# Hypergraph attention opening: gate, node rows and projected rows beside the coefficients' chain, counts moved, first passes ahead of the coefficients

## What was changed

For pair 0 alone, each engine goes through the steps in a new order (`FIRST`). The rows of h, both gate halves and the second half of the projected rows are written to `ps_b`; the gate and the projected rows come between the coefficients' steps, with new waits that follow from the banks. The turning of the coefficients (steps 50 and 52) comes after the other steps, on ScalarE behind the first turn's Relu and Exp. The counts of tiles 4 and 5 are at other steps; those of tiles 6 and 7 come after the first two shifts, and the sum of all counts after turn 2. The degree matmuls come at step 32 and not 24. `ones` has a tile of its own.

```diff
-        ones = elu1[0][:, 0:P]
+        ones_tile = sb("h_ones", [P, P])
+        ones = ones_tile[:, :]
+        def rows_bank(s):
+            return ps_b if s == 0 else ps_a
+        def gate_bank(s, h):
+            return ps_b if s == 0 else own_bank(s, h)
+        FIRST = tuple(range(20)) + (20, 26, 22, 24, 34, 25, 30, 32, 54, 31, 56, 58, 37, 60, 62)
+        COEFFICIENTS = (50, 52)
...  # GpSimd: the steps of pair 0
-                for i in range(C):
+                for i in FIRST:
                     setup_at(0, i)
...  # TensorE
                     if i == 26:
-                        turn_h(s, 0, (e["h_he_below"], 4 * (s + 1)))
+                        turn_h(s, 0, (e["h_he_below"], 4 * (s + 1)) if s else (e["h_aT_copied"], 2))
...
                     if i == 34:
-                        turn_h(s, 1, (e["h_c_added"], s + 1))
+                        turn_h(s, 1, (e["h_c_added"], s + 1) if s else (e["h_hT_copied"], 1))
                     if i == 50 or i == 52:
...
+                            if s == 0:
+                                pe.wait_ge(e["h_irows_copied"], 1)
                         else:
-                            pe.wait_ge(e["h_c_copied"], 2 * s + 1)
+                            pe.wait_ge(*((e["h_c_copied"], 2 * s + 1) if s else (e["h_irows_copied"], 2)))
...
                     if i == 54:
                         pe.wait_ge(e["h_gatee_ready"], s + 1)
-                        pe.wait_ge(e["h_c_copied"], 2 * (s + 1))
-                        nc.tensor.matmul(own_bank(s, 0)[:, :], spread2[:, 1, :], ...
+                        pe.wait_ge(*((e["h_c_copied"], 2 * (s + 1)) if s else (e["h_hT_copied"], 2)))
+                        nc.tensor.matmul(gate_bank(s, 0)[:, :], spread2[:, 1, :], ...
...
                     if i == 58:
                         if s >= 1:
                             pe.wait_ge(e["h_ind_ready"], 2 * s)
+                        else:
+                            pe.wait_ge(e["h_c_added"], 1)
                         node_rows(s, 0, Wind_quads, (e["h_gate_tanh"], 2 * (s + 1)), e["h_irows_ready"])
                     if i == 60:
-                        node_rows(s, 1, Wind_quads, (e["h_irows_copied"], 2 * s + 1), ...)
+                        node_rows(s, 1, Wind_quads, (e["h_irows_copied"], 2 * s + 1) if s else (e["h_gate_tanh"], 2), ...)
...
-                for i in range(C):
+                for i in FIRST + COEFFICIENTS:
...
-                    if i == 24:
+                    if i == 32:
                         degrees()
...  # ScalarE
-                for i in range(4, C):
+                for i in FIRST[4:]:
                     setup_at(0, i)
-                    if i == 26:
+                    if i == 32:
                         act.wait_ge(e["h_deg_ready"], 1)
...
                     nc.scalar.activation(ps_e[:, :], shifted[turn % RING][:, :], ACT.Exp, bias=at)...
+                    if turn == 0:
+                        for step in COEFFICIENTS:
+                            setup_at(0, step)
...  # VectorE
-                COUNTED_AT = {10: 3, 21: 4, 26: 5, 31: 6, 38: 7}
+                COUNTED_AT = {10: 3, 25: 4, 31: 5}
...
-                for i in range(C):
+                for i in FIRST:
...
-                dve.wait_ge(e["a_total_ready"], 1)
-                link(nc.vector.tensor_reduce(odd_all[:, :], ps_g[:, 0:NT], AX.X, ALU.add))
-                nc.vector.tensor_scalar(flag[:, :], odd_all[:, :], 0.0, None, ALU.is_gt)...
-                dve.wait_ge(e["h_deg_ready"], 1)
                 shift(0)
                 shift(1)
+                for t in (6, 7):
+                    count_odd(t)
...
                     if turn + 2 < TURNS:
                         shift(turn + 2)
+                    if turn == 2:
+                        dve.wait_ge(e["a_total_ready"], 1)
+                        ...  # the same sum and flag
```

More of the change, by code:

```diff
@@ L393, in turn_x @@
                             pe.wait_ge(e["h_irows_copied"], 2 * s)
+                            pe.wait_ge(e["h_c_copied"], 2 * s)
                     elif s >= 1:
@@ L437, in turn_h @@
                     for h in range(2):
-                        mm = nc.tensor.matmul(ps_a[lane(h), :], W_twice[lane(k), :], xT[lane(k), half_cols(h)], start=True, stop=True,
+                        mm = nc.tensor.matmul(rows_bank(s)[lane(h), :], W_twice[lane(k), :], xT[lane(k), half_cols(h)], start=True, stop=True,
                                               tile_position=(k * C, h * C))
@@ L486, in setup_at @@
                         pe.wait_ge(e["h_gatee_ready"], s + 1)
-                        pe.wait_ge(e["h_c_copied"], 2 * (s + 1))
-                        nc.tensor.matmul(own_bank(s, 0)[:, :], spread2[:, 1, :], xT[:, half_cols(0)], start=True, stop=True).then_inc(e["h_gate_ready"], 1)
+                        pe.wait_ge(*((e["h_c_copied"], 2 * (s + 1)) if s else (e["h_hT_copied"], 2)))
+                        nc.tensor.matmul(gate_bank(s, 0)[:, :], spread2[:, 1, :], xT[:, half_cols(0)], start=True, stop=True).then_inc(e["h_gate_ready"], 1)
                     if i == 56:
                         pe.wait_ge(e["h_gate_tanh"], 2 * s + 1)
-                        nc.tensor.matmul(own_bank(s, 1)[:, :], spread2[:, 1, :], xT[:, half_cols(1)], start=True, stop=True).then_inc(e["h_gate_ready"], 1)
+                        nc.tensor.matmul(gate_bank(s, 1)[:, :], spread2[:, 1, :], xT[:, half_cols(1)], start=True, stop=True).then_inc(e["h_gate_ready"], 1)
                     if i == 58:
@@ L494, in setup_at @@
                             pe.wait_ge(e["h_ind_ready"], 2 * s)
+                        else:
+                            pe.wait_ge(e["h_c_added"], 1)
                         node_rows(s, 0, Wind_quads, (e["h_gate_tanh"], 2 * (s + 1)), e["h_irows_ready"])
                     if i == 60:
-                        node_rows(s, 1, Wind_quads, (e["h_irows_copied"], 2 * s + 1), e["h_irows_ready"])
+                        node_rows(s, 1, Wind_quads, (e["h_irows_copied"], 2 * s + 1) if s else (e["h_gate_tanh"], 2), e["h_irows_ready"])
                 def turn_adj(t):
@@ L672, in keep_h @@
                         act.wait_ge(e["h_kept_stored"], 64 * s)
-                    nc.scalar.activation(kept[k][:, :], ps_a[:, :], ACT.Copy).then_inc(e["h_hT_copied"], 1)
+                    nc.scalar.activation(kept[k][:, :], rows_bank(s)[:, :], ACT.Copy).then_inc(e["h_hT_copied"], 1)
                 def setup_at(s, i):
@@ L717, in setup_at @@
                             act.wait_ge(e["h_gatee_ready"], s + 1)
-                        nc.scalar.activation(beta[:, half_cols(h)], own_bank(s, h)[:, :], ACT.Tanh, bias=gate_e[:, :]).then_inc(e["h_gate_tanh"], 1)
+                        nc.scalar.activation(beta[:, half_cols(h)], gate_bank(s, h)[:, :], ACT.Tanh, bias=gate_e[:, :]).then_inc(e["h_gate_tanh"], 1)
                     if i == 62:
@@ L970, in _ @@
                         count_odd(COUNTED_AT[i])
-                dve.wait_ge(e["a_total_ready"], 1)
-                link(nc.vector.tensor_reduce(odd_all[:, :], ps_g[:, 0:NT], AX.X, ALU.add))
-                nc.vector.tensor_scalar(flag[:, :], odd_all[:, :], 0.0, None, ALU.is_gt).then_inc(e["a_total_summed"], 1)
-                dve.wait_ge(e["h_deg_ready"], 1)
                 shift(0)
                 shift(1)
+                for t in (6, 7):
+                    count_odd(t)
                 for turn in range(TURNS):
@@ L986, in _ @@
                         shift(turn + 2)
+                    if turn == 2:
+                        dve.wait_ge(e["a_total_ready"], 1)
+                        link(nc.vector.tensor_reduce(odd_all[:, :], ps_g[:, 0:NT], AX.X, ALU.add))
+                        nc.vector.tensor_scalar(flag[:, :], odd_all[:, :], 0.0, None, ALU.is_gt).then_inc(e["a_total_summed"], 1)
                     if p < LAST:
```

## What the kernel has to compute

```python
h = x @ W
alpha = softmax(where(H.T > 0, leaky_relu(h @ a_node, 0.2), NEG), -1)
agg = einsum('ben,bnf->bef', alpha, h)
beta = sigmoid((h @ a_gn)[:, None, :] + (agg @ a_ge)[:, :, None])
all_he = elu(beta[..., None] * h[:, None] + (1 - beta[..., None]) * agg[:, :, None])
industry = einsum('nm,bmf->bnf', adj / deg, x @ W_ind)
se = tanh(elu(agg) @ fcW + fcb) @ av
coefs1 = softmax(where(H > 0, se[:, None, :], NEG), -1)
g = einsum('bne,benf->bnf', coefs1, all_he)
pair = stack([industry, g], 2)
coefs2 = softmax(tanh(pair @ fcW + fcb) @ av, -1)
out = einsum('bnk,bnkf->bnf', coefs2, pair)
```

## Baseline

| | |
|---|---|
| median of 3 runs | 3047.25 us (3045.24 to 3047.93) |
| the profiled execution | 3049.23 us, its span 3047.4 us |
| busy, TensorE / VectorE / ScalarE / GpSimd | 82% / 79% / 66% / 66% |
| VectorE elu of the turns, L983 | x256, 313.0 us |
| VectorE shift of the turns, L958 | x256, 325.4 us |
| GpSimd product with the coefficients, L379 | x256, 602.8 us |
| spread transfers | x512, 256.0 KB each, 4.1 us to landing |

### One profiled run, no edit

One profiled execution on the slowest core, in us unless ns is written; L12 is line 12 of the kernel. 1 busy time (PEld: TensorE's weight loads), 2 busy tenths in 40 slices (PEclk: granted clock), 3 DMA queues, 4 the chain that ended last, 5 costly groups with the idle time before them and its releaser, 6 DMA issues. The chain is left out here.

```text
span 3047.4 us, 62556 instructions
## 1 busy us (share of the span) xinstructions
PE 2499.4 (82%) x25539; PEld 1177.2 (39%) x25539; DVE 2406.8 (79%) x2728; ACT 2004.6 (66%) x2751; POOL 2003.6 (66%) x1473
## 2 busy tenths in 40 slices
PE   5656666656489999999999999999999569599997
PEld 3212121212134444444444444444444357374443
DVE  4899999999489889999899998999899311322998
ACT  3889888888368887878878788787888311221110
POOL 1799898999457888878788787887878422400000
PEclk7668777777689999999999999999999789699999
DMA  6778876788130020020200202002010120500000
GB/s 185 190 203 201 200 191 187 205 201 216 44 78 2 2 37 2 12 31 2 40 2 5 37 2 40 2 2 40 2 23 2 25 90 0 127 1 0 7 7 14
DMA packets 221176, 202.45 MB, mean 66 GB/s; under 512 B 173523, under 2 KB 182995, under 8 KB 220883
## 3 DMA queue, kind: packets, MB, share of 16 engines
q1 hardware_dynamic: 219298, 198.18, 27.5%
q10 hardware_dynamic: 1584, 0.20, 0.0%
HBM read 181.55 MB, written 16.78 MB: 65 GB/s over the span
## 5 line engine op out<-in xcount | busy, mean ns | idle before, releaser
L1569 DVE CUSTOM_DVE_ANT_0 g_tile<-g_ps_s,g_fence 128x1024 f32<-128x1024 f32 x576 | 705.3, 1225 | 161.9 <-PE g_ps_s L1203 91.5
L1581 DVE STREAM_TRANSPOSE g_turned<-g_tile 128x1024 f32<-128x1024 f32 x576 | 714.2, 1240 | 2.0 <-POOL g_tile L1506 1.5
L1360 ACT ACTIVATE g_tile<-g_tile,g_least 128x1024 f32<-128x1024 f32 x576 | 658.6, 1145 | 80.6 <-DVE g_least L1569 80.6
L1506 POOL TENSOR_TENSOR g_tile<-g_tile,g_row_inv 128x1024 f32<-128x1024 f32 x360 | 682.4, 1896 | 28.2
L379 POOL TENSOR_TENSOR h_weighted<-h_elu,h_coef 128x1024 f32<-128x1024 f32 x256 | 602.8, 2364 | 83.9 <-DVE h_elu L983 75.6
L1203 PE MATMUL g_ps_s<-g_x_fold,g_query 64*128 64x512 f32 x2048 | 568.5, 640 | 12.1 <-DVE g_least L1569 11.0
L1235 PE MATMUL g_ps_m<-g_turned,g_x_value 32*64 32x256 f32 x16384 | 525.1, 383 | 20.8 <-issue 18.2
L1500 POOL TENSOR_TENSOR g_row_inv<-g_row_sum,g_minus_one 128x1 f32<-128x1 f32 x576 | 321.6, 559 | 287.1 <-ACT g_tile L1360 285.6
L1235 PEld LDWEIGHTS g_ps_m<-g_turned,g_x_value 32*64 32x64 f32 x16384 | 343.4, 131 | 304.4 <-issue 260.2
L983 DVE SCALAR_TENSOR_TENSOR h_elu<-h_ps_e,h_reluv 128x1024 f32<-128x1024 f32 x256 | 313.0, 1223 | 39.0 <-ACT h_ps_e L783 13.1
L783 ACT ACTIVATE h_ps_e<-h_shifted,h_agg 128x1024 f32<-128x1024 f32 x256 | 285.4, 1115 | 74.8 <-DVE h_elu L983 74.6
(11 more groups left out here) (344 smaller groups left out, 3101.6 us busy)
## 6 DMA issues: line engine op xcount, KB each, us to landing
h_shifted<-h_projected SPq DMA_DIRECT2D x512, 256.0 KB, 4.1
g_x_value<-x SPq DMA_DIRECT2D x32, 256.0 KB, 6.2
g_h_value<-g_hidden SPq DMA_DIRECT2D x32, 256.0 KB, 5.8
h_weighted<-in_adj SPq DMA_DIRECT2D x8, 512.0 KB, 10.1
adjT<-h_adjT SPq DMA_DIRECT2D x8, 512.0 KB, 6.3
g_graph<-in_adj SPq DMA_DIRECT2D x8, 512.0 KB, 7.9
c_adjT<-adjT SPq DMA_DIRECT2D x1, 4096.0 KB, 14.0
k_adjT<-adjT SPq DMA_DIRECT2D x1, 4096.0 KB, 17.5
```

The costliest lines, as they stand in the source:

```text
L1360: nc.scalar.activation(tile[k][:, :], tile[k][:, :], ACT.Exp, bias=least[k][:, :], scale=-1.0, accum_out=row_sum[k][:, :]).then_inc(e["g_p ...
L1506: nc.gpsimd.tensor_tensor(tile[k][:, :], tile[k][:, :], row_inv[k][:, :].broadcast_to([P, N]), ALU.mult).then_inc(e["g_scaled_pool"], 1)
L1569: nc.vector.tensor_tensor_reduce(out=tile[k][:, :], in0=ps_s[n % 2][:, :], in1=fence[:, i, :], scale=1.0, scalar=-LOWEST, op0=ALU.add, op1 ...
L1581: nc.vector.transpose(turned[index(u) % 2][:, :, i, :], tile[n % SLOTS][:, :].rearrange("p (m n) -> p m n", n=ROWS)).then_inc(e["g_turned" ...
```

## On the chip

About level: a run takes 0.36% less time than it did.

The changed kernel takes 3037.28 us (median of 14 runs, 3031.82 to 3046.01) against 3048.3 us before (14 runs, 3042.64 to 3056.9): a ratio of 0.9964, 95% interval 0.9955 to 0.9972, or 8.5 to 13.7 us less of 3048.3. The profiled execution took 3042.38 us, its span 3040.6 us.

A forecast was written before the change was run, and what follows sets the result against it. The opening was taken as bound by one TensorE-ScalarE chain, then VectorE's 256 turns. Beta at about 67.5 us, two shifts and two counts put the first elu near 75, 9.8 earlier, passing in full: 3037.2 us, range 3032.5 to 3042.0.

The forecast's parts named there:

- The 9.8 us forecast for the first elu: VectorE's first elu, at 84.76 us before, would start at about 75 us, some 9.8 us earlier.
- the work was one chain from engine to engine: In the opening, nothing runs beside one chain from TensorE to ScalarE and back; gate and projected rows wait for the coefficients.
- The edge features' tanh: In the opening, still ends near 53.5 us: one early count (2.4 us) leaves its chain, a projection enters.
- The projection between the aggregate's halves: In the opening, ahead of the edge features' tanh, a projection enters the chain, costing up to 2 us.
- the degree matmuls: On the chain after the edge features' tanh and ahead of the gate halves, taking 2 to 4 us.
- beta would end at about 67.5 us: In the opening, after gate halves, projected rows, Exp and copies, beta would come at about 67.5 us, against 80.96 before.
- this case: If the busier TensorE's clock rises above 0.50, each half shrinks by about a microsecond and the gain nears 13 us.
- two shifts and two counts lie between beta and the first elu: On VectorE after beta: two shifts (2.5 us) and two counts (each two passes of 1.22) before the first elu.
- VectorE would then go round at 2.5 us a turn: From the first elu on, VectorE repeats an elu (1.22 us) and a shift (1.27), about 2.5 us, 256 times.
- a gain at the head of the turns reaches the end in full: A later or earlier first elu should pass through the 256 turns to the end in full.
- the coefficients' turning hides behind the counts: At the first turns, turning the coefficients is hidden behind the two counts put after the shifts; no size given.
- The way to the other side: Later TensorE clock settles lower, or the ring's seventh transfer delays turns: 15 us lost, about 3052; slower by over 0.2%, 0.04.

The follow-up runs named there:

- with the total moved: Changed kernel with TensorE's wait for all eight counts, and the sum's product, moved from ahead of turn 0 to the end of turn 1; one run, 3034.40 us.
- the one with filler products: Kernel before with three useless 128x128x512 products on TensorE between the second projection of h and the turning of the coefficients; one run, 3048.95 us.

## Afterwards

### Why the prediction was right, and which of its steps were off

The main cause of the gain: in the opening the two gate halves and both halves of the projected rows, with their copies, used to wait for the softmax coefficients to be turned and copied, and the first shift of the 256 turns waited for them. The change makes them while the coefficients are still being made. Between VectorE's sum of fence and edge scores, which begins the coefficients, and the first elu there were 30.59 us and are 18.92. With gate and rows alone put back behind the coefficients it was 31.48 us, and the kernel took 3048.31 us, 1.0002 of the time before (0.9991 to 1.0013). With their new place kept, and the coefficients' copies and the late counts put back ahead of the first turns, it was 17.98 us, and the kernel was 0.9973 of before (0.9962 to 0.9984). Of the 15.35 us by which beta comes earlier behind the sum, 12.56 go with the place of gate and rows, some 2.6 of them by a faster clock of TensorE there.

The forecast was 3037.2 us and the measurement 3037.28. That it fits to a tenth is luck in three ways. The 9.8 us forecast for the first elu were 11.60 there and came back to 9.71 at the second, since two steps were off and cancelled. The forecast lies 10.05 us below the 3047.25 us that the kernel before had in three runs, 0.25 more than the 9.8 that its terms add up to. And over 14 runs that kernel had 3048.3 us, so the gain in medians is 11.0.

- That the work was one chain from engine to engine, with the gate behind the coefficients for no reason of data: right. The edge features' tanh ended at 53.36 us, forecast 53.5. The projection between the aggregate's halves took 1.97 us, forecast up to 2, and the degree matmuls 3.62, forecast 2 to 4. The absolute time holds only at a clock as low as that of the trace before (0.50 and 0.57 from 34 to 46 us): with a clock of 1.00 there, and the same order, this tanh ended at 47.46 us.
- That beta would end at about 67.5 us: it ended at 65.68. The mis-sized terms are the products, priced at the low clock (2.1 us each). They took 1.30, 1.13 and 1.13 us, as the granted clock was 1.00 from 58 to 64 us, behind the 3.62 us of degree matmuls, against 0.50 in the stretch priced from. The forecast named this case, but not as the likeliest. It is worth 2.65 us against 2.05, 2.08 and 2.08 before, a small part of the 15.28 by which beta came earlier. The Trainium skill, "TensorE: Matmul & The Clock Gate", Part 1, says that an idle engine is throttled and that activity releases the throttle; by that page the denser order gets the faster clock, and this trace agrees. It isn't sure, though: in two other traces with the same order up to here (with the total moved, and with the two late counts in idle time) the first gate half and the two rows products took 1.65 to 1.92 us.
- That two shifts and two counts lie between beta and the first elu: right. It took 7.48 us, forecast 7.4. The counts cost 3.8 of it: with the two made in VectorE's idle time instead, 3.70 us were left from beta to the first elu. Before, these two counts had lain in VectorE's idle time.
- That VectorE would then go round at 2.5 us a turn from the first elu on, so that the shift of the first elu is the gain: this step failed. The second elu came 4.46 us after the first, 1.9 more than before (2.57). TensorE now waits for the last count before it turns the next pair's x, which ScalarE must copy ahead of the second Relu. With this wait moved behind turn 1, the second elu came 2.47 us after the first. So 11.60 us at the first elu became 9.71 at the second.
- That a gain at the head of the turns reaches the end in full: right for the layer. From second elu to the layer's last instruction it is 736.72 us before and 736.76 after, and between 736.23 and 737.20 in all eight traces. From there to the kernel's end two traces can't show it, as the later layers differ by more (last section); the medians can, with 8.5 to 13.7 us.
- That the coefficients' turning hides behind the counts: right. With its copies put ahead of the first Relu, beta to first and second elu stayed at 7.48 and 11.94 us, in one trace.
- The way to the other side, by a lower later clock or the ring's seventh transfer, didn't come about: in the changed kernel's trace no shift waits for a transfer, and the clock over the last layers is about as before (0.84 and 1.00 against 0.85 and 1.00 in 2300 to 2700 and 2700 to 3029 us).

Counted from the sum, 9.8 us of the 11.0 in the medians are accounted for (33.16 - 23.38), and 9.7 by the layer's end; the interval of the time, 8.5 to 13.7 us, holds both. A further part may lie ahead of the sum, where the clock decides. From VectorE's last row maximum to the sum it took 21.67 us before and 22.09 in the changed kernel, both at the low clock; in single traces at full clock from 34 to 46 us it took 17.36 in the old order, and 16.24 and 16.08 in the changed one.

### What to carry to other kernels

In an opening that runs on one chain, look for steps that stand behind another only by program order or by a shared bank, and price them with the copies between them: here four products and their copies were worth 12.56 us at beta, and the rest of the change 2.79. Work that is off the path stays off only in idle time: two counts moved from idle time to behind the shifts cost 3.8 us, and TensorE's wait for their total, ahead of the next pair's x, another 1.9. Follow a forecast to the second and third turn, not only to the first, and compare traces from a common instruction behind the stretch whose speed varies by itself.

### What the runs showed of the hardware

The same instructions in the same order ran at either level of TensorE's clock from one execution to the next. The kernel before and the one with filler products are the same up to 53 us. These rows of the two are of the stretch from 34 to 46 us, those of the kernel before first in each pair:

```profile
34.48 2.08 PE L415 MATMUL h_ps_b<-h_W_diag,h_xT 128*128 128x128 f32 x8 [0.69 <-ACT h_h_rows L688]
37.34 1.09 PE L424 MATMUL h_ps_a<-h_ident,h_logits 128*128 128x128 f32 x4 [0.78 <-ACT h_h_rows L688]
```

```profile
34.46 1.16 PE L415 MATMUL h_ps_b<-h_W_diag,h_xT 128*128 128x128 f32 x8 [0.69 <-ACT h_h_rows L691]
36.40 0.63 PE L424 MATMUL h_ps_a<-h_ident,h_logits 128*128 128x128 f32 x4 [0.78 <-ACT h_h_rows L691]
```

```profile
34.00:46.00 12.00, 7.98 (x32) 6.70 (x32) 4.36 (x12) 3.35 (x6) 0.00 (x0) 0.57 0.18 41
```

```profile
34.00:46.00 12.00, 6.64 (x49) 5.65 (x49) 7.72 (x19) 3.32 (x6) 0.00 (x0) 1.00 0.18 42
```

The granted clock was 0.57 in the one and 1.00 in the other, that is mostly the 1.2 GHz level against 2.4 GHz throughout, and VectorE's sum came 4.33 us earlier. In the changed kernel's trace the clock was 0.50 there, with the total moved 1.00. The Trainium skill, "TensorE: Matmul & The Clock Gate", Part 1, says that how long matmuls stay slow at a kernel's start differs between runs of one kernel; these traces show such a difference 34 us into one.

The second layer, which no kernel here touches, also differs. From its first to its last masked score on VectorE it took 1551.5 us before (850.5 to 2402.0), 1561.6 in the changed kernel (838.5 to 2400.1) and 1557.8 with the counts in idle time (831.3 to 2389.1). VectorE's idle time there ahead of these, waiting for TensorE's scores, was 91.5, 104.0 and 99.8 us. So the spans of the two profiled executions differ by 6.8 us, where the hypergraph layer ended 9.7 earlier: 10.1 are lost between these masked scores, 2.3 are won between the hypergraph layer's end and the first of them, and 4.9 behind the last (645.4 us to the end before, 640.5 after). Whether any of it has to do with the change isn't settled; the kernel with the fillers, which has the old order, had 1558.3 us, and the one with gate and rows put back 1561.0.
